# A preliminary attention stage and six transformer layers on eight cores: one pool of PSUM banks with tables, a one-hot spread in the first stage, its last step in groups of tiles

## What was changed

- Five PSUM banks (the projections', the former output banks and the last one) form one pool; a table `BANK` gives each kind of step its bank, with a second choice for the last two units, and a step waits for whatever filled that bank before it. The attention's output takes the two former transpose banks.
- In the first stage TensorE makes v once (`la_v`) and spreads it with one-hot matrices copied from the identity by ScalarE, where it had a weight matrix per channel. The product is written over the spread in PSUM. Four banks hold spreads instead of six.
- The reciprocal deviation of the first stage's layer norms is one power on GpSimd (`invert_deviations`) instead of eight operations on VectorE. The clears of `vpair` and `kpair` go from GpSimd to ScalarE and come later.
- The last channel of the first stage, the sum and the second layer norm go in three groups: tile 0, tile 1, then the two tiles of the second sequence.
- The loads' order is new: half of the first layer's `Wqkv` ahead, the output weights and tables of constants behind it. GpSimd's splits of these weights and the rotary tables are spread among its `z`.
- All tables of the step order are new.

```diff
 ORDER = {
     "pe": """
-        w1.2'''' ot.1''' v.1' wo.0''' tr.3'' pt.0'' w2.0'''' qk.1'' mean.0''' pv.0'' proj.0 tr.0' pt.1'' proj.2
-        ln.0''' tr.2' pv.1'' w1.0''' proj.1 tr.1' ot.0'' v.0 w1.1''' qk.0' proj.3""",
+        proj.0 proj.1 pv.0'' ln.0''' tr.0' pt.1'' tr.2' proj.2 ot.0'' tr.1' pv.1'' qk.0' w1.0''' v.0 proj.3 ot.1''
+        w1.1''' w1.2''' tr.3' wo.0'' w2.0''' v.1 mean.0'' pt.0' qk.1'""",
...
+BANK = {
+    "proj.0": (4, 4), "proj.1": (3, 3), "proj.2": (1, 1), "proj.3": (2, 2), "v.0": (0, 0), "v.1": (3, 3),
+    "tr.0": (0, 0), "tr.1": (2, 2), "tr.2": (4, 4), "tr.3": (4, 4), "pt.0": (0, 0), "pt.1": (2, 4),
+    "ot.0": (0, 3), "ot.1": (1, 1), "wo.0": (1, 1), "mean.0": (1, 1), "ln.0": (1, 2), "w1.0": (4, 4),
+    "w1.1": (3, 3), "w1.2": (0, 0), "w2.0": (2, 1)
+}
...
-        SPREAD = (b_o[1], b_proj[1], b_c, b_proj[0], b_sim, b_o[0])
-        LA_OUT = b_tr[0]
+        SPREAD = (b_o[1], b_proj[1], b_proj[0], b_sim)
+        LA_OUT = (b_o[0], b_c, b_tr[0])
+        GROUPS = ((0, 0, 1), (0, 1, 1), (1, 0, NT))
...
+        FILLED = (b_proj[0], b_proj[1], b_o[0], b_o[1], b_c)
+        BEFORE, latest = {}, {}
+        for step in PROGRAM["pe"]:
+            place_of = step[0] if step[0] in ("qk", "pv") else bank_index(*step)
+            BEFORE[step] = latest.get(place_of)
+            latest[place_of] = step
...
             def spread(m):
                 if m == 0:
-                    pe.wait_ge(la_wc, 2)
-                if m == 5:
-                    pe.wait_ge(la_k_exp, 1)
+                    pe.wait_ge(la_e_made, 1)
+                    pe.wait_ge(la_vc, 1)
                 if m >= len(SPREAD):
-                    pe.wait_ge(la_kv_done, m - len(SPREAD) + 1)
-                pe.matmul(SPREAD[m % len(SPREAD)][:], la_wv[:, m, :], la_x, start=True, stop=True).then_inc(la_spread, 1)
+                    pe.wait_ge(la_scanned, m - len(SPREAD) + 1)
+                pe.matmul(SPREAD[m % len(SPREAD)][:], la_e[:, m, :], la_v, start=True, stop=True).then_inc(la_spread, 1)
...
-            pool.memset(vpair[0][:].rearrange("p w s m d -> p (w s m d)"), 0.0)
-            pool.memset(kpair[:].rearrange("p m s n -> p (m s n)"), 0.0).then_inc(zeroed, 1)
...
+            def invert_deviations(done, i0, n):
+                pool.wait_ge(ln_varied, done)
+                pool.wait_ge(zeroed, 1)
+                pool.tensor_tensor(ln_r[:, i0:i0 + n], ln_v[:, i0:i0 + n], power[:].broadcast_to([P, n]), ALU.pow).then_inc(ln_inverted, 1)
...
-                link(dve.tensor_scalar(ln_v[:, tiles], stat2[:, tiles, 1], EPS_LN, None, ALU.add))
-                for k in range(RSQRT_OPS):
-                    link(rsqrt(k, ln_v[:, tiles], ln_t[:, tiles], ln_s[:, tiles], ln_r[:, tiles]))
+                dve.tensor_scalar(ln_v[:, tiles], stat2[:, tiles, 1], EPS_LN, None, ALU.add).then_inc(ln_varied, 1)
...
             def product(m):
                 dve.wait_ge(la_spread, m + 1)
-                if m >= LA_RING:
-                    dve.wait_ge(la_scanned, m - LA_RING + 1)
-                dve.tensor_tensor(la_kv[m % LA_RING], SPREAD[m % len(SPREAD)][:], la_k, ALU.mult).then_inc(la_kv_done, 1)
+                kv = SPREAD[m % len(SPREAD)][:]
+                dve.tensor_tensor(kv, kv, la_k, ALU.mult).then_inc(la_kv_done, 1)
...
-                dve.tensor_tensor_scan(la_sc[m % LA_RING], la_carry, la_kv[m % LA_RING], 0.0, ALU.mult, ALU.add).then_inc(la_scanned, 1)
+                dve.tensor_tensor_scan(la_sc[m % LA_RING][:, cols], la_carry[:, cols], SPREAD[m % len(SPREAD)][:, cols], 0.0, ALU.mult,
+                                       ALU.add).then_inc(la_scanned, 1)
...
+            scan(LH - 1, slice(0, T))
+            last_z(0)
+            last_z(1)
+            scan(LH - 1, slice(T, TOKENS))
+            attended(0)
+            last_z(2)
+            attended_scaled(0)
+            attended(1)
+            attended(2)
+            attended_scaled(1)
+            attended_scaled(2)
```

More of the change, by code:

```diff
@@ L78 @@
     "pe": """
[L79 to L83, removed]
@@ L84 @@
-    "act": """
[L85 to L91, removed]
@@ L92 @@
-    "dve": """
[L93 to L98, removed]
@@ L99 @@
-    "pool": """
[L100 to L105, removed]
+        proj.0 proj.1 pv.0'' ln.0''' tr.0' pt.1'' tr.2' proj.2 ot.0'' tr.1' pv.1'' qk.0' w1.0''' proj.3 v.0 ot.1''
@@ L110 @@
     "pe": """
[L111 to L114, removed]
+        proj.0''' proj.1''' proj.3''' v.0''' proj.2''' v.1''' proj.0'' proj.2'' proj.1'' tr.0''' tr.2''' v.0''
@@ L321, in build, with channels, group_tiles, groups_until @@
         end_tr, end_added, end_stored = sem("end_tr"), sem("end_added"), sem("end_stored")
-        SPREAD = (b_o[1], b_proj[1], b_c, b_proj[0], b_sim, b_o[0])
-        LA_OUT = b_tr[0]
-        NORMED = (b_tr[1], b_c)
+        SPREAD = (b_o[1], b_proj[1], b_proj[0], b_sim)
+        LA_OUT = (b_o[0], b_c, b_tr[0])
+        NORMED = (b_tr[1], b_tr[1], b_tr[0])
+        GROUPS = ((0, 0, 1), (0, 1, 1), (1, 0, NT))
+        def channels(g):
+            b, t, n = GROUPS[g]
+            return b, slice(t * P, (t + n) * P), slice(t * P + 1, (t + n) * P + 1)
+        def group_tiles(g):
+            b, t, n = GROUPS[g]
+            return slice(NT * b + t, NT * b + t + n)
+        def groups_until(unit):
+            return 1 + max(g for g, (b, t, n) in enumerate(GROUPS) if NT * b + t <= unit)
         block = ctx.enter_context(nc.Block())
@@ L343, in halves, with bank_index, bank @@
             return ap.rearrange("p (h a d) -> p h a d", h=8, a=2)
[L345 to L359, removed]
+        FILLED = (b_proj[0], b_proj[1], b_o[0], b_o[1], b_c)
+        def bank_index(kind, part, unit):
+            return BANK[f"{kind}.{part}"][unit >= UNITS - 2]
+        def bank(*step):
+            return FILLED[bank_index(*step)]
+        BEFORE, latest = {}, {}
[3 more added lines that the diff above has]
+            latest[place_of] = step
         EMPTIES = {"proj": roped, "v": v_copied, "tr": tr_copied, "pt": pt_copied, "ot": ot_copied, "qk": sim_shifted,
                    "pv": on_done, "wo": x1_done, "mean": lnt_done, "ln": xn_done, "w1": h_done, "w2": x2_done}
+        FILL_AT = (0, 1)
         Z_DVE = (LH - 2, LH - 1)
@@ L511, in _, with add_parts, rows_to_channels @@
             pe.wait_ge(zeroed, 1)
-            pe.matmul(LA_OUT[:], ident[:], zero[:].broadcast_to([P, TOKENS]), start=True, stop=False, skip_group_check=True)
+            pe.matmul(LA_OUT[-1][:, 0:T], ident[:], zero[:].broadcast_to([P, T]), start=True, stop=False, skip_group_check=True)
             pe.wait_ge(la_wout_loaded, 16)
-            for m in range(LH):
-                need_z(pe, m)
-                for i in range(TILES):
-                    mm = pe.matmul(LA_OUT[:, i * D:(i + 1) * D], la_z[m % LA_RING][:, i * P:(i + 1) * P], la_wout[:, m, :],
-                                   start=False, stop=m == LH - 1, skip_group_check=True)
-                mm.then_inc(la_summed, 1)
+            def add_parts(m, g):
+                b, t, n = GROUPS[g]
+                for k in range(n):
+                    i = NT * b + t + k
+                    mm = pe.matmul(LA_OUT[g][:, k * D:(k + 1) * D], la_z[m % LA_RING][:, i * P:(i + 1) * P], la_wout[:, m, :],
+                                   start=n == 1 and m == 0, stop=m == LH - 1, skip_group_check=True)
+                return mm
+            for m in range(LH - 1):
                 if m + len(SPREAD) < LH:
                     spread(m + len(SPREAD))
-            def rows_to_channels(b):
-                pe.wait_ge(ln_normed, 2 + b)
-                for t in range(NT):
-                    mm = pe.transpose(NORMED[b][:, t * P:(t + 1) * P], ln_x[:, NT * b + t, :], ident[:])
+                need_z(pe, m)
+                for g in range(len(GROUPS)):
+                    mm = add_parts(m, g)
+                mm.then_inc(la_summed, 1)
+            for g in range(len(GROUPS)):
+                pe.wait_ge(la_z_dve, len(Z_DVE) + g)
+                add_parts(LH - 1, g).then_inc(la_out_done, 1)
+            def rows_to_channels(g):
+                b, t0, n = GROUPS[g]
+                pe.wait_ge(ln_normed, 2 + g)
+                for t in range(t0, t0 + n):
+                    mm = pe.transpose(NORMED[g][:, t * P:(t + 1) * P], ln_x[:, NT * b + t, :], ident[:])
                 mm.then_inc(ln_tr, 1)
             rows_to_channels(0)
+            pe.wait_ge(la_scanned, LH + 1)
             pe.matmul(b_sim[:], ident[:], zero[:].broadcast_to([P, 512]), start=True, stop=False, skip_group_check=True).then_inc(sim_opened, 1)
@@ L547, in project @@
                 layer, _, _ = place(unit)
-                n, _, before = PROJ_FILLS[fill]
                 if layer == 0:
@@ L553, in project @@
                 need(pe, x_lo_done, 0, unit)
-                emptied(pe, before)
-                o, i = b_proj[n % 2][:], ring(layer, chunk)
+                emptied(pe, BEFORE[fill])
+                if BEFORE[fill] is None and bank(*fill) in LA_OUT:
```

(124 more changed lines are left out.)

185 lines of the change are left out of this document (99 added, 86 removed).

## The program it belongs to

```python
x = L0_attn_x                                   # (16, 256, 128)
x = x + linear_attention(layernorm(x))          # 16 heads of 8 channels, causal
x = x + six_layers(layernorm(x))

# linear_attention
q, k, v = split(x @ w.T, 3)
k_exp = exp(k * 8 ** -0.5) + 1e-6
qs = softmax(q * 8 ** -0.5) / cumsum(k_exp, over tokens)
y_t = sum over s <= t of (qs_t . k_exp_s) * v_s      # per head
return y @ w_out

# each of six_layers; shift = half of the channels moved by one token
x = attn(shift(x)) + x      # Wqkv 128x3072, 16 heads of 64, l2norm of q and k, rotary, window 32, Wo
x = ffn(shift(x)) + x       # layernorm, W1 128x682, a * gelu(gate), W2 341x128
```

## The kernel as it stood

| | before |
|---|---|
| median of 3 runs | 499.12 us |
| the profiled execution's own time | 499.91 us |
| span of its slowest core (core 5) | 497.3 us |
| spans of the 8 cores | 493.1 to 497.3 us |
| mean granted TensorE clock, cores | 0.951 to 0.971 |
| TensorE busy (core 5) | 453.4 us, 91% |
| VectorE busy | 433.6 us, 87% |
| ScalarE busy | 390.7 us, 79% |
| GpSimd busy | 321.3 us, 65% |

### One profiled run, no edit

The page is one execution under the profiler, slowest core; times in us unless marked ns, Lnnn a source line. Parts: engine busy times, 40 slices in busy tenths (PEclk is TensorE's granted clock), DMA queues, the critical chain, the costliest instruction groups (busy, mean ns, idle before and its releaser), DMA issues.

```text
span 497.3 us, 14820 instructions; the slowest of 8 cores (493.1 to 497.3 us)
## 1 busy us (share of the span) xinstructions
PE 453.4 (91%) x5299; PEld 368.8 (74%) x5299; DVE 433.6 (87%) x977; ACT 390.7 (79%) x741; POOL 321.3 (65%) x347
## 2 busy tenths in 40 slices
PE   4865588899999999999999999999999999999985
PEld 3434356788888878888888887888888888878873
DVE  6698889899999999999999999998999999889552
ACT  1401458799889999889998989998899989889851
POOL 7248277688648777856976587796478767645400
PEclk8797689999999999999999999999999999999995
DMA  7400423153602435330635133354116312320300
GB/s 192 137 2 0 132 75 84 42 129 106 191 13 77 112 93 179 79 82 19 153 88 180 30 88 77 98 147 141 45 45 163 76 25 67 88 52 25 89 2 21
DMA packets 22311, 42.83 MB, mean 86 GB/s; under 512 B 4960, under 2 KB 8160, under 8 KB 21472
## 3 DMA queue, kind: packets, MB, share of 16 engines
q1 hardware_dynamic: 22240, 41.90, 31.0%
HBM read 17.65 MB, written 0.26 MB: 36 GB/s over the span
## 4 chain that ended last, share of the span: by engine, by line
PE 70%; DVE 13%; issue 7%; ACT 4%; POOL 2%; DMA 2%; SPq 1%; POOLq 0%; DVEq 0%; ACTq 0%
PE b_tr L570 13%; PE b_o L593 9%; PE b_sim L541 9%; PE b_proj L556 8%; PE b_proj L558 6%; PE b_proj L557 6%; PE b_c L638 5%; PE b_c L614 5%; PE b_c L647 3%; PE b_c L624 2%; DVE ropes L1018 2%; DVE rsq_x L1030 2%; DVE ropec L1017 2%; DVE ss L1024 1%; SPq L436 1%
## 5 line engine op out<-in xcount | busy, mean ns | idle before, releaser
L858 POOL TENSOR_TENSOR qn<-ropec,ropes 128x512 f32<-128x512 f32 x96 | 122.1, 1284 | 12.3 <-DVE ropes L1018 11.9
L863 POOL TENSOR_TENSOR qn<-qn,rinv 128x512 f32<-128x512 f32 x96 | 99.2, 1045 | 9.6 <-DVE rinv L920 9.5
L556 PE MATMUL b_proj<-wqkv_hi,xs_hi 128*128 128x512 f32 x144 | 70.8, 492 | 5.9 <-DVE ropes L1018 3.0
L881 POOL TENSOR_TENSOR xs_lo<-XS,xs_hi 128x128 fp32r<-128x128 f32 x24 | 11.0, 459 | 96.0 <-ACT xs_hi L723 96.0
L728 ACT ACTIVATE sq<-b_proj 128x512 f32<-128x512 f32 x96 | 57.3, 597 | 17.1 <-PE b_proj L558 15.8
L1024 DVE TENSOR_REDUCE ss<-sq 128x8 f32<-128x512 f32 x96 | 64.9, 678 | 5.7 <-ACT sq L728 4.1
L1017 DVE TENSOR_TENSOR ropec<-b_proj,rots 128x512 f32<-128x512 f32 x96 | 65.5, 682 | 3.6 <-ACT sq L728 0.7
L1018 DVE TENSOR_TENSOR ropes<-b_proj,rots 128x512 f32<-128x512 f32 x96 | 65.2, 679 | 0.0
L558 PE MATMUL b_proj<-wqkv_hi,xs_lo 128*128 128x512 f32 x144 | 58.1, 403 | 0.0
L570 PE MATMUL b_tr<-ident,qn 128*128 128x128 f32 x384 | 57.8, 273 | 0.2 <-POOL qn L863 0.2
L819 POOL TENSOR_TENSOR wqkv_lo<-wqkv,wqkv_hi 128x512 fp32r<-128x512 f32 x36 | 46.0, 1285 | 18.5 <-ACT wqkv_hi L688 18.4
(11 more groups left out here) (162 smaller groups left out, 1002.0 us busy)
## 6 DMA issues: line engine op xcount, KB each, us to landing
vpair<-Vt SPq DMA_DIRECT2D x144, 130.0 KB, 2.5
wqkv<-Wqkv SPq DMA_DIRECT2D x6, 1536.0 KB, 8.1
vpair<-Vt SPq DMA_DIRECT2D x72, 65.0 KB, 2.2
wo<-Wo SPq DMA_DIRECT2D x6, 512.0 KB, 4.4
w<-W SPq DMA_DIRECT2D x6, 341.0 KB, 4.8
w<-W SPq DMA_DIRECT2D x6, 192.0 KB, 5.7
vpair<-w_out SPq DMA_DIRECT2D x1, 512.0 KB, 7.1
qks<-qk_scale SPq DMA_DIRECT2D x6, 64.0 KB, 8.5
```

The source lines that it names most:

```text
L556: pe.matmul(o, xs_hi[unit % 2][:], wqkv_hi[:, i, :], start=True, stop=False)
L858: pool.tensor_tensor(qn[:, c, :], ropec[:, n, :], ropes[:, n, :], ALU.add).then_inc(rope_added.sem, 1)
L863: pool.tensor_tensor(heads8(qn[:, c, :]), heads8(qn[:, c, :]), rinv[:, 8 * c:8 * c + 8].unsqueeze(2).broadcast_to([P, 8, DH]), ALU.mult).t ...
```

## Timing with the edit

Faster: a run takes 7.3% less time than it did.

The changed kernel takes 462.65 us (median of 4 runs, 461.81 to 463.8) against 499.12 for the kernel before, a ratio of 0.927 (95% interval 0.924 to 0.930): faster by 36.5 us. In the profiled execution the slowest core's span falls from 497.3 to 462.0 us.

A forecast was written before the change was run, and what follows sets the result against it. TensorE was taken to bound the kernel after the fill, so gains had to come mainly from the head: 4, 1.5 and 5 us there, 2 from the fill and 0.5 from the drain, 13 us in sum, giving 486 us, range 478 to 495.

The forecast's parts named there:

- New orders and banks in the layers: In the layers after the fill, new orders and banks only win or lose small gaps, a few us over the run.
- The case for a loss: Steady order: second feed-forward product and mean wait 0.8 us in each of 24 units, costing 19 us, ending at 505; slower 0.10.
- The first layer norm's root as one power on GpSimd: Head, first layer norm: one power of about 1 us replaces eight VectorE operations, long clears go to ScalarE; 4 us gained.
- The loop over the channels: Head, loop over eight channels keeping VectorE busy: products left in PSUM give back 0 to 4 us, taken as 1.5.
- From the last channel's scan to the first projection: End of the head: second root becomes a power and one tile goes first, about 7 us instead of 12, 5 gained.
- The fill: First units: five shared banks let projections run ahead of the ropes, cutting TensorE's idle time; 2 us gained.
- the drain: End of the kernel: may give 0.5 us.

## Looking back

### Why the prediction was wrong, point by point

The prediction was 486 us, 13 us faster; measured were 462.65, 36.5 us faster. The direction was right, the size was not. The main cause of the outcome is two changes of about equal weight. The rewritten first stage with its loads gives 17.0 us: alone, with the old step tables and banks, it took 481.44 us against 498.42 for the kernel before in the same runs. The new order of the steps over the pooled banks gives the other 18.8 us, 16.4 of them between the first and the last output projection.

- **New orders and banks in the layers: a few us over the whole run, because TensorE was busy 98.37 us of 100 there.** This is the step that failed; 16.4 us came from there. A unit (one tile in one layer) fell from 17.42 to 16.62 us with the same matmuls. The busy share counted lost time as work: by it the matmuls of a unit were busy for 17.14 us before and for 16.60 after, though they are the same; the profile models their ends. The weight loads show more: they stood idle for 18.1 us of 100 before and 15.1 after, which is 3.15 and 2.51 us in a unit. The Trainium skill, in "Perfetto Trace Analysis", section "Identifying the Most-Contended Engine", says that the matmuls' busy share is no good measure of how close TensorE is to its limit and names the share of the peak arithmetic rate and the weight loads' busy share instead; here the latter stood at 81.90 us of 100 before and 84.87 after, and the trace agrees.
- **Where the 0.80 us of a unit lie.** Counted from each matmul's start to the next one's, over units 2 to 20: the second feed-forward product, behind which a score step had to wait, takes 0.39 us less (0.98 to 0.59), the projections 0.35 (0.2 of it ahead of the output projection), the mean 0.18, the first feed-forward products 0.09, the output projection 0.07; the transposes take 0.30 more. Not all of this is waits: the mean's 0.42 us were the same in every unit, and with the pool alone too, and became 0.24 when another step came behind it. Why was not tested.
- **What the waits were for.** The profile named the emptying of one PSUM bank, 7.8 us in total between 110 and 400 us ahead of the output projection. But in every unit that step's weight load started 0.11 us after ScalarE's copy of its operand, which ended some 0.25 us behind the emptying: it was the copy. With every fill on one of the pooled banks and the old order, the kernel took 478.52 us, only 2.9 us less than with the old banks, and a unit 17.37 us: the output projection still waited for its copy, and the score step for the copy of the keys. The new order comes to these copies later, to the output projection's 0.36 us after its end. With one step of it moved, the score step set directly behind the second feed-forward product, TensorE waited for the key copy again, a unit took 18.35 us and the kernel 493.65. And the new order without the pool, on the old banks for 14 units, took 603.84 us. So the gain belongs to both: the order takes most of these waits away, the pool makes the order possible. Which moved step gives how much of the 0.8 us was not settled; one swap in the old order, the second key transposes ahead of the output projection, gave nothing (478.19 us).
- **The case for a loss: the second feed-forward product and the mean too close behind what they wait for, 0.8 us lost in each unit.** This did not come. The step ahead of the second feed-forward product takes 1.79 us from start to start in every unit, so nothing waits there, and the one ahead of the mean 0.80 where the shortest takes 0.77. That a unit gained the same 0.8 us is chance.
- **The first layer norm's root as one power on GpSimd, with its clears moved to ScalarE: 4 us.** Right: 4.9 us up to the normalised input, 0.5 of which is an input that landed earlier. Most of the rest is the clears' and not the power's, by an estimate from rows, as no run parts the two: the root's first operation on VectorE took 3.88 us and ended with GpSimd's clear, and 0.17 us later on without one. Behind it, up to the first scan, came 1.4 us that the sum lacked: TensorE's clock over the first 20 us was granted at 0.98 on average instead of 0.74 (of its two levels, 1.2 and 2.4 GHz, the upper one nearly all the time), TensorE had been idle for 0.57 us instead of 5.27 ahead of the first transposes, and the matmul for k took 1.10 us instead of 2.04.
- **The loop over the channels, with products left in PSUM: 1.5 us of 0 to 4.** The mechanism was right, the size too small: 3.6 us, a channel every 1.71 us instead of 2.42. And the term left out what lies behind the loop: with the products alone put back to SBUF the kernel took 471.37 us, 8.7 more, and the first projection came 8.5 us later, 2.6 of it in the loop and 5.9 behind it. There TensorE stood idle for 4.38 us, up to 37.8, for a multiplication of GpSimd, which VectorE's scans held up, and then summed at a granted clock of 0.50 up to 43.2 us.
- **From the last channel's scan to the first projection, one tile first and a power as root: 5 us.** The size was right: 5.8, from 12.09 to 6.31 us. But the forecast left out TensorE's clock, which was granted at 0.50 over this whole stretch before and at 1.00 after; how the 5.8 us divide was not tested.
- **The fill, 2 us by the shared banks, and the drain, 0.5.** From the first projection to the first output projection 3.0 us were gained on the slowest cores and 1.9 by the median of the eight, so the number was near, but by luck: most of it goes with TensorE's clock. In the kernel before every core spent 3.6 to 17.4 us of this stretch at a granted clock of 0.50, after the change 0 to 6.8. On cores that stayed at 1.00 throughout, the stretch took 33.0 us with the new first stage and the old order on the old banks, 32.8 with the pool and 32.4 in the changed kernel, so the banks alone give some 0.2 us. At the end 0.3 us were gained on the slowest cores and none by the median.

### What to carry to other kernels

A TensorE that is busy 98.37 us of 100 can still give 0.80 us of a unit's 17.42, as here: compare the starts of the same steps, and look at the idle time of the weight loads, before calling a stage bound. A wait that the profile puts on one buffer may have a second condition that ends a little later, here 0.25 us; free the buffer alone, and if the time stays, look for the copy that ends just ahead of the next start. A pool of buffers and an order of steps are then worth trying together, since here neither gave the gain alone.

### What the runs showed of the hardware

VectorE's scan with both operands in SBUF and GpSimd's operations beside it took turns: with the products in SBUF most scans took 1.64 to 2.05 us and a GpSimd split 2.19, and with the products in PSUM 1.21 and 1.27. The Trainium skill, in "SBUF — State Buffer", section "SBUF: two separate sides", says that the two engines share one pair of ports as an exclusive lock, and that an operation of VectorE with two SBUF inputs needs it against one of GpSimd that reads SBUF; these numbers agree. By the Trainium skill, same page, section "Who interferes with whom", an operation of VectorE with at most one SBUF input does not contend, as the 1.21 us of every full scan of the loop in the changed kernel show. What was not expected is how far it reaches: GpSimd, held as well, delayed TensorE's sums behind it, these then ran at the lower clock, and the 0.4 to 0.8 us of a scan became 8.7 us of the kernel.
